# A fused token, attention and expert kernel: expert products issued two experts at a time, expert shares loaded in one run per partition, projection rounds moved into earlier slots

**Profiler page.** One profiled execution on the slowest core, in us unless ns is written; L12 is line 12 of the kernel. 1 busy time (PEld: TensorE's weight loads), 2 busy tenths in 40 slices (PEclk: granted clock), 3 DMA queues, 4 the chain that ended last, 5 costly groups with the idle time before them and its releaser, 6 DMA issues.

```text
span 646.3 us, 9416 instructions
## 1 busy us (share of the span) xinstructions
PE 572.3 (89%) x3319; PEld 300.5 (46%) x3319; DVE 462.6 (72%) x1139; ACT 346.2 (54%) x762; POOL 38.6 (6%) x63
## 2 busy tenths in 40 slices
PE   5999999999999658874399578899999999999997
PEld 2555555555555333333266478444444444444443
DVE  2776677688888897676599668677776666666663
ACT  2544444477777549702233233666666666666663
POOL 0000000000000000000299200000000000000000
PEclk9999999999999858985599655699999999999999
DMA  8425222322200002000100007288787888877752
GB/s 222 115 68 179 67 68 72 93 65 72 82 21 2 2 9 77 0 5 0 32 1 2 0 2 232 61 266 247 252 253 241 258 248 247 244 242 242 242 186 76
DMA packets 56393, 77.42 MB, mean 120 GB/s; under 512 B 18347, under 2 KB 51912, under 8 KB 56200
## 3 DMA queue, kind: packets, MB, share of 16 engines
q1 hardware_dynamic: 54875, 75.42, 38.3%
q10 hardware_dynamic: 1472, 1.41, 0.8%
HBM read 73.09 MB, written 3.74 MB: 119 GB/s over the span
## 4 chain that ended last, share of the span: by engine, by line
PE 77%; DVE 12%; POOL 5%; ACT 3%; issue 2%; DMA 1%; ACTq 0%; POOLq 0%; DVEq 0%
PE ps L937 16%; PE ps L926 15%; PE ps L630 9%; PE ps L675 9%; PE ps L664 6%; PE ps L813 3%; PE ps L704 3%; POOL work L1238 3%; PE ps L951 2%; PE ps L948 2%; POOL work L1235 2%; PE ps L904 2%; PE ps L895 1%; PE ps L688 1%; PE ps L795 1%
## 5 line engine op out<-in xcount | busy, mean ns | idle before, releaser
L1746 DVE TENSOR_TENSOR vx<-vx 128x448 f32<-128x448 f32 (+1 forms) x240 | 135.6, 606 | 69.5 <-ACT vx L1189 55.7
L1189 ACT ACTIVATE vx<-ps,bias 128x448 f32<-128x448 f32 (+1 forms) x240 | 136.1, 618 | 87.8 <-PE ps L926 86.5
L937 PE MATMUL ps<-vx 128*64 128x448 f32 (+1 forms) x480 | 114.0, 555 | 0.1
L926 PE MATMUL ps<-stack,wts 64*128 64x448 f32 (+1 forms) x720 | 105.7, 401 | 1.9 <-ACT vx L1189 1.9
L1000 ACT ACTIVATE work<-ps,bias 128x448 f32<-128x448 f32 x140 | 78.1, 637 | 39.7 <-PE ps L664 39.6
L926 PEld LDWEIGHTS ps<-stack,wts 64*128 64x128 f32 x720 | 59.6, 190 | 77.5 <-ACT vx L1189 61.1
L1291 DVE TENSOR_TENSOR work<-work,vx 128x448 f32<-128x448 f32 x140 | 79.9, 614 | 19.1 <-ACT work L1000 19.1
L630 PE MATMUL ps<-vx,wts_f 128*64 128x448 f32 x280 | 59.6, 562 | 6.0 <-DMA vx<-in_pair_dram 6.0
L675 PE MATMUL ps<-work,w_sb 128*64 128x448 f32 x280 | 58.8, 550 | 0.0
L937 PEld LDWEIGHTS ps<-vx 128*64 128x64 f32 x480 | 24.0, 135 | 35.6 <-DVE vx L1746 23.2
L1235 POOL TENSOR_TENSOR work<-vx 112x256 f32<-112x256 f32 x29 | 18.0, 622 | 317.6 <-DVE vx L1590 315.7
(11 more groups left out here) (236 smaller groups left out, 840.1 us busy)
## 6 DMA issues: line engine op xcount, KB each, us to landing
vx<-cw_rows SPq DMA_DIRECT2D x28, 1792.0 KB, 8.0
vx<-in_pair_dram SPq DMA_DIRECT2D x27, 291.0 KB, 3.1
vx<-in_pair_dram SPq DMA_DIRECT2D x54, 116.0 KB, 3.5
out_dram<-h SPq DMA_DIRECT2D x28, 112.0 KB
vx<-cw_rows SPq DMA_DIRECT2D x2, 896.0 KB, 5.1
work<-in_table_dram SPq DMA_DIRECT2D x1, 1780.0 KB, 8.7
work<-in_table_dram SPq DMA_DIRECT2D x1, 839.0 KB, 4.5
cw_rows<-stack_f SPq DMA_DIRECT2D x7, 56.0 KB, 1.6
```

The costliest lines, as they stand in the source:

```text
L926: mm = pe.matmul(ps[:, e % 2 * 2 + side, 0:n], w[rows, e * HID:(e + 1) * HID], x[m % 2][rows, 0:n], start=(step == 0), stop=(step == 2))
L937: mm = pe.matmul(ps[side * C:(side + 1) * C, 4 + m % 2, 0:units_of(m) * TU], ew2_sb[:, e * C:(e + 1) * C], act_of(m, e, side), start=(e == ...
L1189: act.activation(act_of(m, e, side), ps[:, e % 2 * 2 + side, 0:units_of(m) * TU], ACT.Gelu, bias=eb1_sb[:, e:e + 1])\
L1746: dve.tensor_tensor(g3d, g3d, shares[:, :, side, e % 4], ALU.mult).then_inc(s["e_gm"], 1)
```

**Timings so far.**

| quantity | value |
|---|---|
| median of three executions | 649.29 us |
| profiled execution, its own time | 648.15 us |
| profiled execution, its span | 646.3 us |
| PE (TensorE matmul) busy | 572.3 us, 89% of the span |
| DVE (VectorE) busy | 462.6 us, 72% |
| ACT (ScalarE) busy | 346.2 us, 54% |
| 210 to 250 us: PE / DVE / ACT busy, granted PE clock | 25.5 / 35.1 / 23.6 of 40 us, 0.66 |
| 250 to 300 us: PE / DVE / ACT busy, granted PE clock | 38.2 / 31.8 / 25.3 of 50 us, 0.86 |
| 440 to 600 us: PE / DVE / ACT busy, granted PE clock | 160.0 / 112.2 / 98.5 of 160 us, 1.00 |
| 440 to 600 us: share of the DMA engines, rate | 0.80, 248 GB/s |
| start of the output turn (L948) in one block and in the next | 510.24 and 526.05 us |
| one gelu (ACT L1189) / one share multiply (DVE L1746), mean; four of each per two experts | 618 / 606 ns |
| VectorE's share multiply (L1746) waiting for a share load, 410 to 630 us | 12.9 us in 14 waits, longest 2.4 us |

**Task.**

```python
# token block: t is the unfolded 3x3 patch (576 values per pixel)
h1 = relu(t @ W1 + b1); s = sigmoid(h1 @ W2 + b2); h = (t * s) @ W3 + b3
h = concatenate([h, txt], axis=1)                       # (4, 3213, 64)
# attention on layernorm(h): near scores, and far scores through 7 Haar vectors over time
q, k, v = x @ W_Q, x @ pinv(W_Q).T, x @ W_V.T           # rotated and normalised q, k
attn_coef = (W_h.T @ q) @ (W_h.T @ k).T * scale         # sums of q and k over segments of time
h = h + (softmax(scaled(attn)) @ v) @ W_O.T
# experts on xf = layernorm(h): the best two of 8, gelu with erf, hidden width 128
for e in range(8):
    acc += cw[:, e, None] * (gelu(xf @ w1[e] + b1[e]) @ w2[e] + b2[e])
h = h + acc
```

**Change tried.**

- In the expert stage TensorE issues the up products of two experts, then the down products of two experts; the distance between up and down is 2 experts instead of 3, and the output turn and its copy move to match.
- The gate weights are stored in another order (half, tile, expert of the half), so that one partition's shares of a half buffer are one contiguous run in DRAM (14,336 bytes instead of eight runs of 1,792). The last gate step, which writes that order, becomes up to four operations; the bias block of the experts is loaded in the matching order, in six transfers instead of one.
- The text's projection round moves to pair 9 of the token block, and two more rounds go into pair 13, which then has six. Two rounds stay behind the last pair; the last of them uses PSUM banks 2 and 3 instead of 6 and 7, and the last turn of tokens bank 0.
- The variance part of the first layer norm is made within pair 13, and VectorE's work behind the last pair is put in another order.
- The table products (`rope_sums`) are issued two steps ahead of the value products (`value_sums`), and start before the last tokens are out.

The core of the diff:

```diff
-LAG = 3
+LAG = 2
...
-NORM_ENDS = [24, JOBS + 1]
+NORM_ENDS = [22, JOBS + 1]
+TEXT_SLOT = 9
 ROUND_AT = {(i, q): 4 * (i - 8) + q for i in range(8, PAIRS) for q in range(4)}
+ROUND_AT[TEXT_SLOT, 4] = JOBS
+ROUND_AT[PAIRS - 1, 5] = 4 * (PAIRS - 9) + 3
+ROUND_AT[PAIRS - 1, 3] = 4 * (PAIRS - 8)
+ROUND_AT[PAIRS - 1, 4] = 4 * (PAIRS - 8) + 1
+IN_ORDER = [ROUND_AT[i, q] for i in range(8, PAIRS) for q in (0, 1, 2, 5, 3, 4) if (i, q) in ROUND_AT] + [JOBS - 2, JOBS - 1]
+POS = {n: at for at, n in enumerate(IN_ORDER)}
...
+        def banks_of(n):
+
+            return 2 if n == JOBS - 1 else 6
+
+        def turn_bank(i):
+
+            return 0 if i == PAIRS - 1 else 6
+
+        def round_out(n, lo, hi):
+
+            k = banks_of(n)
+            return ps[0:TP, k:k + 2, 0:6 * C].rearrange("p s (t c) -> p t s c", t=2)[:, :, :, lo:hi]
...
-                rows = cw_rows[2 * m * UT * E:(2 * m * UT + t) * E, :]\
-                    .rearrange("(o t h r) c -> o h t (r c)", o=1, h=2, r=4)[:, half]
-                sp.dma_start(cw_b[half][:, 0:t * 4 * TP].rearrange("p (t c) -> p t c", t=t), rows.to_broadcast([128, t, 4 * TP]))\
-                  .then_inc(d_cw[half], 16)
+                r0 = 2 * m * UT * E + half * t * 4
+                row = cw_rows[r0:r0 + t * 4, :].rearrange("(o r) c -> o (r c)", o=1)
+                sp.dma_start(cw_b[half][:, 0:t * 4 * TP], row.to_broadcast([128, t * 4 * TP])).then_inc(d_cw[half], 16)
...
-            sp.dma_start(b2_blk, ffn_b2).then_inc(s["d_ffn2"], 16)
+            by_half = ffn_b2.rearrange("(n t h e) c -> n h t e c", n=2, h=2, e=4)
+            for n in range(2):
+                for half in range(2):
+                    r = n * 64 + half * 32
+                    sp.dma_start(b2_blk[r:r + 32, :], by_half[n, half]).then_inc(s["d_ffn2"], 16)
+            for half in range(2):
+                sp.dma_start(b2_last[half * 16:half * 16 + 16, :], by_half[0, half, 0:4, :, 0:256]).then_inc(s["d_ffn2"], 16)
...
+            def text_turn():
+
+                pe.wait_ge(s["d_txt"], 64)
+                for n in range(2):
+                    k = B * TI + 2 * n
+                    mm = pe.transpose(ps[:, 7, n * TP:(n + 1) * TP], h[0:TP, k * C:(k + 2) * C], ident[0:TP, 0:TP])
+                mm.then_inc(s["b_tps"], 1)
+
+            def text_round():
+
+                pe.wait_ge(s["b_t"], 1)
+                pe.wait_ge(s["o_out"], TEXT_SLOT)
+                for n in range(2):
+                    for side in range(2):
+                        rows = slice(side * C, (side + 1) * C)
+                        mm = pe.matmul(ps[0:TP, 6 + side, n * 3 * C:(n + 1) * 3 * C],
+                                       text_t[rows, n * TP:(n + 1) * TP], w_qkv[rows, :], start=True, stop=True)
...
+                rounds_at(i, 5)
                 residual(step_of(i, 2))
                 rounds_at(i, 3)
...
+                if i == TEXT_SLOT:
+                    text_turn()
                 taps_out(i, 0)
                 taps_out(i, 1)
+                if i == TEXT_SLOT:
+                    text_round()
+                else:
+                    rounds_at(i, 4)
...
+            pe.wait_ge(s["s_sig"], 2 * CHUNKS * PAIRS)
+            round_in(JOBS - 2)
+            round_in(JOBS - 1)
             turn(PAIRS - 1)
-            for n in range(len(ROUND_AT), JOBS):
-                round_in(n)
-
-            pe.wait_ge(s["d_txt"], 64)
-            for n in range(2):
-                k = B * TI + 2 * n
-                mm = pe.transpose(ps[:, 0, n * TP:(n + 1) * TP], h[0:TP, k * C:(k + 2) * C], ident[0:TP, 0:TP])
-            mm.then_inc(s["b_tps"], 1)
-            pe.wait_ge(s["b_t"], 1)
-            pe.wait_ge(s["b_free"], JOBS)
-            for n in range(2):
-                for side in range(2):
-                    rows = slice(side * C, (side + 1) * C)
-                    mm = pe.matmul(ps[0:TP, 6 + side, n * 3 * C:(n + 1) * 3 * C],
-                                   text_t[rows, n * TP:(n + 1) * TP], w_qkv[rows, :], start=True, stop=True)
-            mm.then_inc(s["b_ps"], 1)
...
+                        if at == 0 and g == 1:
+                            pe.wait_ge(s["o_out"], PAIRS)
                         if at == 0 and g >= 2:
                             pe.wait_ge(s["b_pick"], g - 1)
                         side = at % 2
-                        mm = pe.matmul(ps[side * C:(side + 1) * C, 1 + g % 2, :], tab("rope")[:, n * C:(n + 1) * C],
+                        mm = pe.matmul(ps[side * C:(side + 1) * C, 1 - g % 2, :], tab("rope")[:, n * C:(n + 1) * C],
...
-            for j in range(NU):
-                value_sums(j)
-                rope_sums(j)
+            for j in range(NU + 2):
+                if j < NU:
+                    rope_sums(j)
+                if j >= 2:
+                    value_sums(j - 2)
...
-            for k in range(E * NM + LAG):
+            for k in range(0, E * NM + LAG, 2):
                 m, e = k // E, k % E
                 if m < NM:
                     up_product(m, e)
-                if k == 1:
+                    up_product(m, e + 1)
+                if k == 0:
                     turn_weights(1)
                 if k == LAG:
-                    pe.wait_ge(s["d_ffn2"], 32)
+                    pe.wait_ge(s["d_ffn2"], 112)
                     pe.wait_ge(s["g_logit"], 3)
                 if k >= LAG:
                     down_product((k - LAG) // E, (k - LAG) % E)
+                    down_product((k - LAG) // E, (k - LAG) % E + 1)
                 if m == 5 and e == 0:
                     pe.wait_ge(s["g_cwt"], 2)
                     turn_weights(2)
-                if m >= 1 and e == LAG + 1 and m < NM:
+                if 1 <= m < NM and e == LAG:
                     turn_out(m - 1)
...
-            turned_copy(PAIRS - 1)
             value_root(0)
             norm_root(0)
-            for n in range(len(ROUND_AT), JOBS):
-                round_out_of(n)
-            act.wait_ge(s["b_tps"], 1)
-            act.activation(text_t, ps[:, 0, 0:2 * TP], ACT.Copy).then_inc(s["b_t"], 1)
-            round_out_of(JOBS)
+            rounds_at(PAIRS - 1, 4)
+            turned_copy(PAIRS - 1)
+            round_out_of(JOBS - 2)
+            round_out_of(JOBS - 1)
             act.wait_ge(s["b_free"], JOBS + 1)
-            for j in range(2):
+            for j in range(6):
                 scale_values(j)
             norm_root(1)
             value_root(1)
-            for j in range(2, NU):
+            for j in range(6, NU):
...
-                    if m >= 1 and e == LAG - 1:
+                    if m >= 1 and e == 1:
...
+            def value_variances(n):
+
+                k0, k1 = (NORM_ENDS[n - 1] if n else 0) * B, NORM_ENDS[n] * B
+                dve.wait_ge(s["ln_bn"], PAIRS + 1 if n else PAIRS - 1)
+                b6 = lnb.rearrange("p (t c) -> p t c", c=6)[:, k0:k1]
+                variances(dve, "ln1", 10 * n, b6, vare[:, k0:k1], rstd[:, k0:k1])
...
+                if i == PAIRS - 1:
+                    value_variances(0)
...
-            dve.wait_ge(s["ln_bn"], PAIRS - 1)
             value_norms(0)
-            tokens_out(PAIRS - 1)
             norms(0)
             weigh_qk(0)
             weigh_qk(1)
+            products(ROUND_AT[PAIRS - 1, 4])
+            weigh_qk(2)
+            weigh_qk(3)
+            stats_of(PAIRS - 2)
+            products(JOBS - 2)
+            weigh_qk(4)
+            products(JOBS - 1)
+            weigh_qk(5)
+            tokens_out(PAIRS - 1)
             stats_of(PAIRS - 1)
-            dve.wait_ge(s["d_txt"], 64)
-            for b in range(B):
-                at = B * TI + b
-                ins = dve.bn_stats(lnb[:, at * 6:(at + 1) * 6], h[0:TP, at * C:(at + 1) * C])
-            ins.then_inc(s["ln_bn"], 1)
-            weigh_qk(2)
-            done = 3
-            for n in range(len(ROUND_AT), JOBS + 1):
-                products(n)
-                weigh_qk(done)
-                done += 1
-            dve.wait_ge(s["ln_bn"], PAIRS + 1)
+            value_variances(1)
+            weigh_qk(6)
+            weigh_qk(7)
+            done = 8
             value_norms(1)
...
-                    dve.tensor_tensor(cw[:, t0 * E:t1 * E], pb, kp, ALU.mult).then_inc(s["g_cw"], 1)
+                    full = (t1 - t0) // (2 * UT) * 2 * UT * E
+                    for lo, hi, t in ((0, full, 2 * UT), (full, (t1 - t0) * E, UT)):
+                        for half in range(2):
+                            if lo < hi:
+                                src_of = "p (m t h e) -> p m h t e"
+                                a, b = (ap[:, lo:hi].rearrange(src_of, t=t, h=2, e=4)[:, :, half] for ap in (pb, kp))
+                                dst = cw[:, t0 * E + lo:t0 * E + hi].rearrange("p (m h t e) -> p m h t e", h=2, t=t, e=4)[:, :, half]
+                                ins = dve.tensor_tensor(dst, a, b, ALU.mult)
+                    ins.then_inc(s["g_cw"], 1)
```

(100 more changed lines are left out.)

2 lines of the change are left out of this document (1 added, 1 removed).

**After the run.** Change in run time: -3.2%.

The changed kernel took 628.06 us (median, 627.83 to 629.76), the kernel before 649.88 us on the same chip; the ratio is 0.9681, 95% interval 0.9655 to 0.9707. That is 20.7 us less by the ratio (19.0 to 22.4) and 21.8 us by the two medians, against 23.5 us in the prediction's sum and 24.3 us in its stated time of 625.

What follows compares the result with a forecast made beforehand. TensorE was taken to set the expert stage's pace, VectorE the table stage's up to 285 us. Terms -21 + 2 - 8 + 3 + 0.5 gave -23.5 us; stated time 625 us, 8 in 10 between 617 and 635.

Steps and rivals of the forecast that it cites:

- the prediction's sum: Whole kernel: -21 (expert pairs) + 2 (waits) - 8 (table stage) + 3 (slots) + 0.5 (gate step) = -23.5 us.
- Products of one kind cost less where they follow each other: Expert stage, TensorE: two experts in pairs take 3.05 us, not 3.42; 1.45 us less per block, 21 us over 14.5 blocks.
- Two microseconds are lost to waits at block starts: Expert stage: share loads just fit a block of 14.4 us instead of 15.8; 2 us taken off the gain for waits.
- the way to the other side: Expert stage: if long runs land in 10.5 us instead of 7.9, blocks lengthen, total about 655 us; slower had chance 0.03.
- start 10 us earlier: Behind the token block: with two projection rounds left instead of five, table products can start about 10 us earlier.
- 8 us of that arrive at the stage's end: Table stage: VectorE's weighing and picking bounds it, so about 8 us of the earlier start arrive at its end.
- the projection rounds moved into the strip pairs cost 3 us there: Token block: three moved rounds cost their slots 3 us, mostly in pair 13, where TensorE already waits for ScalarE.
- VectorE bounds the table stage up to its end: Table stage: VectorE's weighing and picking bounds it up to 285 us, leaving about 8 us gained at its end.
- The longer last gate step costs 0.5 us: Last gate step, which writes the new share order: its greater length costs 0.5 us.

**Why the prediction came out as it did.**

The direction was right, and the time lay inside the range, 3 us above the forecast of 625. The main cause is the order of TensorE's products in the expert stage. Up products (split parts, two row halves side by side, 64x128) and down products (fp32, two column halves side by side, 128x64) alternated for every expert, at 1.71 us per expert; in pairs two experts take 3.08 us. A block of eight went from 15.8 to 14.41 us, while TensorE was busy without a gap at full clock in both. With the pairs alone undone, the kernel went back to 646.4 us (ratio to the kernel before 0.9966, against 0.9681 for the whole change): 18.3 us of the gain hang on the order of the products. With the expert part alone on the old kernel the time was 630.3 us, the ratio 0.9702.

The steps of the prediction, one by one:

- Products of one kind cost less where they follow each other; the forecast was 3.05 us per two experts, though its two parts, 1.41 and 1.6 us, add up to 3.0. Measured were 3.08 us. That is 2 x 1.71 - 3.08 = 0.34 us less for two experts, four times per block; 14.5 blocks give 20 us, close to the 21 us of the sum. The Trainium skill, TensorEngine Tiling (Array Packing), section Key Properties, says that changing the tiling mode drains the engine. Both traces agree that each change costs time, 0.17 us on the mean; whether the drain, the change of number format or the way the weight loads overlap costs it, no run here tells apart.
- Two microseconds are lost to waits at block starts, since the share loads fit only just. There are no such waits: blocks followed each other at 14.41 us. It is not that the loads became faster (6.4 instead of 7.9 us to landing with one run per partition): with the old layout, landing in 8.0 us, VectorE waited 15.9 us in all for shares, and the block was still 14.41 us and the kernel 625.5 us. The expert stage as a whole took 216.9 us instead of 235.9, so about 1 of the blocks' 20 us did not arrive; at the stage's end TensorE was idle for 4.5 us instead of 3.9, and the rest was not followed up. The forecast for the whole stage, 21 less 2 less 0.5 us, comes near the 19.0 us measured in part because this loss stands in the place of the waits, which is luck.
- Longer runs could land slower, the way to the other side. They landed sooner, the DMA engines' busy share in the expert stage fell from 0.88 to 0.73 for the same traffic (old and new layout, both with pairs), and no time came of it.
- Table products (the matmuls with the rotation and segment table) start 10 us earlier, 8 us of that arrive at the stage's end, and the projection rounds moved into the strip pairs cost 3 us there. Table products started 7.4 us earlier by the two traces, and 9.1 us if the later start-up is taken out. The cost in the strip pairs was the term that was mis-sized: it was about 6 us, 1.8 us where the text's round went and 4.2 us in the last pair. The forecast placed the cost where TensorE already waits for ScalarE; but 3.3 of the 4.2 us in the last pair are time in which TensorE is busy (25.8 instead of 22.5 us, granted clock 0.89 and 0.93), and 0.9 us are waits. Behind the token block 10 us were gained where the clock stayed up, not 8: VectorE's first segment pick (the operation that takes the finished sums of a group of segments out of PSUM) came 21.1 instead of 28.7 us behind the last output products, and the second pick 1.9 instead of 4.3 us behind the first. The two errors partly cancel. Counted from the second convolution, net of the slots, the last pick came 3.8 us earlier with single products again and 4.3 us earlier with the old share layout, where the clock stayed up, and 1.5 us earlier in the changed kernel's profiled execution, against 5 in the forecast. By whole times, the change without its expert part is worth 1.4 us by the ratios and 2.2 us by the medians, which is not clear of the noise.
- VectorE bounds the table stage up to its end. This holds up to the first pick only. Eight more VectorE operations ahead of the second norms, 5.8 us, made the kernel 7.1 us longer, although TensorE had had table products to do since before 240 us. From the third pick on VectorE waits for TensorE at every pick but the last, and from the third pick to the last all six kernels take the same 24.86 us, with the old order of table products and with the new.
- The longer last gate step costs 0.5 us. It was not tried alone, and it does not stand out: from the last pick to the expert stage are 125.2 and 125.9 us with the old step, and 125.2 to 126.3 us with the longer one.

The forecast did not have what idle time of TensorE can cost in the table stage. With its products made early, TensorE stood idle for 2.13 us until VectorE's first pick in the changed kernel's profiled execution; from the second pick to the third its granted clock was then 0.54, mostly the lower of the two levels (1.2 GHz), and the third pick came 2.6 us later than in the executions without the dip. With the eight VectorE operations added it was idle for 6.00 us, and the same stretch was as long. In an execution without the dip it had been idle for 0.27 us.

Two traces alone misled here: with the last segment pick at 284.5 and 284.7 us, the moved rounds seemed to give nothing. A start-up that was 1.7 us later with the same instructions, and those 2.6 us at the lower clock, hid most of the 4 us.

**What to carry to other kernels.**

Where TensorE is without a gap and alternates between two kinds of products (row halves against column halves), count the changes: issue as many of one kind in a row as PSUM banks and the engines behind allow, and size the gain by runs of the same kind elsewhere in the same trace. Work moved forward into slots is paid in the slots: count TensorE's own time for it, and not only the waits. An early start of a producer shortens the stage only where its consumer waits for it; here it saved 2.4 us between the first two picks, and ahead of the first pick VectorE's queue of work decided. To compare two traces by stage, count from an event behind the start-up, and look for stretches at another granted clock. A DMA that shows up in an engine's waits (15.9 us here) is worth nothing to speed up while the engine that sets the pace stays busy all the same.

**What the hardware showed beyond that.**

- The same 1,792 KB broadcast to 128 partitions landed in 6.4 us from runs of 14,336 bytes and in 8.0 us from runs of 1,792 bytes, in kernels that differ in little else; the busy share of the DMA engines was 0.73 and 0.88. The Trainium skill, DMA: Bandwidth & Descriptors, section Specifications, puts the smallest transfer for full rate at 512 bytes; both runs lie above that, and the measurement still shows a busy share that is a fifth higher with the shorter runs.
- The second convolution, with nothing ahead of it that the experiments changed, started between 15.4 and 18.4 us in six profiled executions: at 15.4 and 15.8 us where TensorE's granted clock between 12 and 20 us was 1.00, and at 17.1 to 18.4 us where it was 0.79. In the latest of them the first convolution also began 1.0 us later than in the others.
- TensorE's clock between 250 and 265 us was granted at 0.61, 0.77, 0.99 or 1.00. The two lower values stand in the two executions in which TensorE had been idle for 6.00 and 2.13 us just before, waiting for VectorE's first pick. From 232 to 250 us it had been busy 11.0 to 12.4 of 18 us in all of them. That the idle time brings the dip is suggested by these executions and was not tested by itself.
